# Adding epsilon to two variances on GpSimd instead of VectorE, in an adaLN transformer block on 8 cores

## The chip, the cores and the metric

One Trainium2 chip, 8 cores, each with a batch element of its own. The metric is the device time of the slowest core in microseconds (us). Engines are called by short names: PE (TensorE, the matrix engine), DVE (VectorE), ACT (ScalarE), POOL (GpSimd), SP (SyncE, which here only issues transfers).

## What is computed

Per core x has 1024 rows of 128 values. The block is (reference, cut):

```python
mod = (_silu(c) @ wmod)            # sa, ca, ga, sb, cb, gb
h = _layernorm(x) * (1 + ca) + sa
x = x + ga * attn(h, Wq, bq, Wk, bk, Wv, bv)     # causal, one head
h = _layernorm(x) * (1 + cb) + sb
x = x + gb * ffn(h, W_fc, W_proj)  # relu squared, then a count of spikes
# _layernorm: (x - m) / sqrt(v + 1e-05)
```

## The kernel before

The 1024 rows are 8 tiles of 128, taken in 4 chunks of two tiles (0 to 3). The order of the work on each engine is written out by hand, one list of calls per engine; the engines are tied only by semaphores. Nothing plans or reorders it.

The first norm of a chunk `c` runs like this. DVE (`statistics1`, L811, with the helper `sums`, L800) takes `bn_stats` of the two tiles (L804), `bn_aggr` of each (L807, result `mv`: mean and variance of each tile) and adds epsilon to the two variances (L809, result `var`), a tile of 128 partitions by 2 columns. Each of the five instructions adds 1 to the semaphore `stats1_step[c]`, so the value 4 means that the aggregates are there and 5 that epsilon has been added. GpSimd (`deviation1`, L1038) waits for 5 and raises `var` to the power -0.5 (L1040, result `rstd`). For chunks 0 and 1 `deviation1_shifted` (L1042) does the same with `minus` (L1044, the negated means, released at 4), power (L1046) and `back` (L1049, their product) for ScalarE, which normalises these two chunks (L609). Chunks 2 and 3 are normalised on DVE (`normalise1`, L818, result `z`).

Then PE transposes z (step T1, L387). ScalarE and DVE take from it the key (`key`, L618 on ScalarE), its rounded high part (`key_h`, L614) and the low part (`key_l`: on GpSimd for chunks 0 to 2, L1069, on DVE for chunk 3, L823). A query of the chunk (step Q) is three matmuls (L265 to L267, in `three`), which wait for `key_l`.

The lists around the change. DVE: `statistics1(2)`, the half gate a (three instructions, of which `gate_a`, L773, is the last), `statistics1(3)`, `value_weight` (`wv_ga`, L788), `normalise1(2)`, `columns_b`, `gate_bias_row`, `normalise1(3)`, the low part of query 0 (`q_l`, L833), the half gate b (`gate_b`, L783, is its last), the low part of key 3, the low part of query 1. GpSimd: `deviation1_shifted(0)`, `deviation1_shifted(1)`, `deviation1(2)`, `key_low_part(0)`, `deviation1(3)`, `key_low_part(1)`, `key_low_part(2)`, then `x_res`. PE: T1 of chunk 1, the second modulation (L344, L345), query(0), gate b, values 0, T1 of chunk 2, values 1, query(1), T1 of chunk 3, values 2, the scores of tiles 1 and 0, query(2), query(3), the scores of tile 2 and on.

Of the kernel before, what the change touches and what calls it, by code (L numbers as in the profile page):

```python
# [8 lines left out]
ALU = mybir.AluOpType  # L9
# [6 lines left out]
LN_EPS = 1e-5  # L16
# [32 lines left out]
def build(nc, x, w_qk, w_mod_a, w_gate_v, w_mod_b, w_fc_t, w_proj_t, out):  # L49
# [19 lines left out]
    def tiles(c):  # L69
        return range(2 * c, 2 * c + 2)  # L70
# [4 lines left out]
    def rows(c):  # L75
        return slice(2 * c, 2 * c + 2)
# [23 lines left out]
    }  # L100
    ORDER = list(STEPS)
    FILL_BANK = 7


    KEY_LOW_FROM_BANK = [3]
# [3 lines left out]
    with ctx:  # L109
        def sb(name, shape, dt=F32):  # L110
            return ctx.enter_context(nc.sbuf_tensor(name, shape, dt))
# [4 lines left out]
        def sems(name, n=NC):  # L116
            return [sem(f"{name}{i}") for i in range(n)]
# [31 lines left out]
        stats1, mv1 = sb("stats1", [P, NT, 6]), sb("mv1", [P, NT, 2])  # L149
        var1, rstd1 = sb("var1", [P, NT]), sb("rstd1", [P, NT])  # L150
# [11 lines left out]
        x1 = sb("x1", [P, NT, D])  # L162
# [33 lines left out]
        stats1_step, rstd1_ready, z1_ready = sems("stats1_step"), sems("rstd1_ready"), sems("z1_ready")  # L196
# [64 lines left out]
        def _(pe):  # L261
# [55 lines left out]
            def warm_up(n):  # L317
                for _ in range(n):
                    mm(psum[:, FILL_BANK, 0:PAIR], warm[:, 0:P], warm[:, 0:PAIR], start=True, stop=True)  # L319

            def keep_busy(n):
                for _ in range(n):
                    mm(psum[:, FILL_BANK, :], warm[:, 0:P], warm[:, :], start=True, stop=True)  # L323

# [414 lines left out]
        def _(dve):  # L739
            v = nc.vector  # L740
# [59 lines left out]
            def sums(c, src, stats, mv, var, signal):  # L800
                for t in tiles(c):
                    if src is x1:
                        dve.wait_ge(x1_step[t], 2)
                    v.bn_stats(stats[:, t, :], src[:, t, :]).then_inc(signal, 1)  # L804
                for i, t in enumerate(tiles(c)):
                    dve.wait_ge(signal, i + 1)
                    v.bn_aggr(mv[:, t, :], stats[:, t, :]).then_inc(signal, 1)  # L807
                dve.wait_ge(signal, 4)
                v.tensor_scalar_add(var[:, rows(c)], mv[:, rows(c), 1], LN_EPS).then_inc(signal, 1)  # L809

            def statistics1(c):  # L811
                dve.wait_ge(x_loaded[c], 16)
                sums(c, x_in, stats1, mv1, var1, stats1_step[c])
# [55 lines left out]
            def statistics2(c):  # L869
                sums(c, x1, stats2, mv2, var2, stats2_step[c])  # L870
# [154 lines left out]
        def _(pool):  # L1025
            g = nc.gpsimd

            def constants():
# [6 lines left out]
                g.affine_select(out=mask[:, T - P:T], in_=mask[:, T - P:T], compare_op=ALU.is_ge, fill=MASKED,  # L1035
                                base=0, pattern=[[-1, P]], channel_multiplier=1).then_inc(const_step, 1)

            def deviation1(c):  # L1038
                pool.wait_ge(stats1_step[c], 5)
                g.tensor_tensor(rstd1[:, rows(c)], var1[:, rows(c)], minus_half[:, :], ALU.pow).then_inc(rstd1_ready[c], 1)  # L1040

            def deviation1_shifted(c):  # L1042
                pool.wait_ge(stats1_step[c], 4)
                g.tensor_scalar(minus1[:, rows(c)], mv1[:, rows(c), 0], -1.0, None, ALU.mult).then_inc(back1_step[c], 1)  # L1044
                pool.wait_ge(stats1_step[c], 5)
                g.tensor_tensor(rstd1[:, rows(c)], var1[:, rows(c)], minus_half[:, :], ALU.pow).then_inc(rstd1_ready[c], 1)  # L1046
                pool.wait_ge(rstd1_ready[c], 1)
                pool.wait_ge(back1_step[c], 1)
                g.tensor_tensor(back1[:, rows(c)], minus1[:, rows(c)], rstd1[:, rows(c)], ALU.mult)\  # L1049
                    .then_inc(back1_step[c], 1)  # L1050
# [56 lines left out]

            constants()
            deviation1_shifted(0)
            deviation1_shifted(1)  # L1110
            deviation1(2)
            key_low_part(0)
            deviation1(3)
            key_low_part(1)
            key_low_part(2)
# [69 lines left out]
```

## Time and profile before

| | |
|---|---|
| median of three runs | 53.25 us (53.13 to 53.37) |
| the profiled execution's own time | 53.32 us |
| its span on the slowest core, core 3 | 51.5 us |
| spans of the eight cores | 50.0 to 51.5 us |
| busy on core 3: PE, DVE, ACT, POOL | 46.0, 39.5, 30.4, 25.4 us |
| the chain that ended last: PE, DVE, ACT, issue | 83%, 8%, 4%, 1% |

A row of a timeline gives when a group of instructions starts, how long it is from its first start to its last end, the engine, the line, the operation, the tiles written and read with their shape, and how many instructions the group has; in brackets how long the engine stood idle before it and which instruction released it. PEld is PE's loading of weights, which runs ahead of the matmuls. Neighbours on one engine may overlap by some hundredths of a microsecond, as one starts while the one ahead is still writing.

### The profile page before, as it was taken

To read this page: it belongs to the slowest core of one execution; us is meant where nothing else is said; L and a number is where in the kernel's file an instruction comes from. 1 tells how busy PE (TensorE), PEld (TensorE's weight loads), DVE (VectorE), ACT (ScalarE), POOL (GpSimd) and SP (SyncE) were. 2 spreads that over 40 slices of the span, in tenths; PEclk is the share of its full clock that TensorE was granted. 3 is DMA by queue.
4 is the path that set the end of the run, shared out by engine and by line. 5 is a ranking of instruction groups with operands and counts; after the bars stand their busy time and mean duration, and the time that the engine had idled before them with its cause. 6 is when DMAs were issued, how large, how long until landed. Compare 5 with 4: busy or idle time off the path is not lost.

```text
span 51.5 us, 1141 instructions; the slowest of 8 cores (50.0 to 51.5 us)
## 1 busy us (share of the span) xinstructions
PE 46.0 (89%) x347; PEld 42.1 (82%) x347; DVE 39.5 (77%) x157; ACT 30.4 (59%) x73; POOL 25.4 (49%) x50
## 2 busy tenths in 40 slices
PE   4999999799999999999999999999999999996000
PEld 3665379599998998899999989999999999995000
DVE  0045709999999999699997993977999089899930
ACT  0394807696968999979257677483357925800000
POOL 5807180973899000270084969530534892965100
PEclk9999999999999999999999999999999999999998
DMA  0696896000000000000000000000000000006131
GB/s 0 141 267 158 214 272 223 0 0 0 0 13 6 0 0 6 0 0 0 0 0 0 0 13 0 0 0 0 0 0 0 0 6 13 0 1 201 43 111 51
DMA packets 2598, 2.24 MB, mean 44 GB/s; under 512 B 288, under 2 KB 2336, under 8 KB 2592
## 3 DMA queue, kind: packets, MB, share of 16 engines
q1 hardware_dynamic: 1728, 1.57, 11.4%
q10 hardware_dynamic: 864, 0.59, 3.9%
q8 instruction: 3, 0.05, 0.4%
q14 instruction: 3, 0.02, 0.2%
HBM read 1.64 MB, written 0.52 MB: 42 GB/s over the span
## 4 chain that ended last, share of the span: by engine, by line
PE 83%; DVE 8%; ACT 4%; issue 1%
PE psum L440 16%; PE psum L473 10%; PE psum L265 9%; PE psum L267 9%; PE psum L266 9%; PE psum L429 8%; DVE spikes L910 7%; PE psum L319 7%; PE psum L323 6%; PE psum L404 3%; PE psum L448 2%; PE psum L387 2%; ACT z L609 1%; DVE y_out L917 1%; PE psum L329 1%; ACT key_h L614 1%
## 5 line engine op out<-in xcount | busy, mean ns | idle before, releaser
L910 DVE SCALAR_TENSOR_TENSOR spikes<-psum,spikes 128x128 f32<-128x128 f32 x40 | 8.9, 282 | 1.6 <-PE psum L473 1.3
L440 PE MATMUL psum<-values,probs_t 128*128 128x128 f32 x72 | 9.3, 276 | 0.0
L440 PEld LDWEIGHTS psum<-values,probs_t 128*128 128x128 f32 x72 | 8.6, 192 | 0.2 <-issue 0.2
L473 PE MATMUL psum<-wproj_sb,act 128*128 128x128 f32 x64 | 7.6, 275 | 0.0
L473 PEld LDWEIGHTS psum<-wproj_sb,act 128*128 128x128 f32 x64 | 7.4, 192 | 0.0
L662 ACT ACTIVATE relu<-psum 128x512 f32<-128x512 f32 x8 | 4.6, 597 | 3.5 <-PE psum L267 3.2
L633 ACT ACTIVATE probs<-logits,neg_max 128x128 f32<-128x128 f32 (+7 forms) x8 | 6.2, 770 | 0.8 <-DVE neg_max L848 0.8
L848 DVE CUSTOM_DVE_ANT_0 logits<-psum,mask 128x128 f32<-128x128 f32 (+7 forms) x8 | 5.7, 737 | 0.0
L265 PE MATMUL psum<-h_h,wfc_h 128*128 128x256 f32 x16 | 4.9, 303 | 0.0
L429 PE MATMUL psum<-ident,probs 128*128 128x128 f32 x36 | 4.7, 272 | 0.0
L267 PE MATMUL psum<-h_h,wfc_l 128*128 128x256 f32 x16 | 4.5, 282 | 0.0
L266 PE MATMUL psum<-h_l,wfc_h 128*128 128x256 f32 x16 | 4.5, 281 | 0.0
L804 DVE BATCH_NORM_STATS2 stats<-x_in 128x6 f32<-128x128 f32 x8 | 1.9, 281 | 3.3 <-DMA x_in<-x 3.3
L265 PE MATMUL psum<-key_h,q_h 128*128 128x384 f32 (+4 forms) x12 | 4.3, 359 | 0.0
L429 PEld LDWEIGHTS psum<-ident,probs 128*128 128x128 f32 x36 | 4.1, 140 | 0.2
L267 PE MATMUL psum<-key_h,q_l 128*128 128x384 f32 (+4 forms) x12 | 4.1, 343 | 0.0
L266 PE MATMUL psum<-key_l,q_h 128*128 128x384 f32 (+4 forms) x12 | 4.1, 342 | 0.0
L639 ACT ACTIVATE probs_t<-psum 128x384 f32<-128x384 f32 (+3 forms) x7 | 3.1, 449 | 1.5 <-PE psum L429 1.5
L319 PE MATMUL psum<-const-bfloat16-1.0 128*128 128x256 bf16 x15 | 3.4, 415 | 0.8 <-PEq L1178 0.8
L1092 POOL TENSOR_TENSOR spikes<-x,inverse_row 128x128 f32<-128x128 f32 x8 | 3.5, 455 | 1.0 <-DVE x L866 1.0
L1097 POOL TENSOR_TENSOR act<-relu 128x512 f32<-128x512 f32 x3 | 3.1, 1040 | 1.8 <-ACT relu L662 1.8
L323 PE MATMUL psum<-const-bfloat16-1.0 128*128 128x512 bf16 x10 | 3.8, 515 | 0.0
(119 smaller groups left out, 111.3 us busy)
## 6 DMA issues: line engine op xcount, KB each, us to landing
x_in<-x SPq DMA_DIRECT2D x4, 128.0 KB, 4.0
out<-y_out SPq DMA_DIRECT2D x5, 64.0 KB, 1.8
wfc_sb<-w_fc_t SPq DMA_DIRECT2D x1, 256.0 KB, 5.7
wproj_sb<-w_proj_t SPq DMA_DIRECT2D x1, 256.0 KB, 5.8
mod_b_sb<-w_mod_b SPq DMA_DIRECT2D x1, 192.0 KB, 5.1
out<-y_out ACTq DMA_DIRECT2D x3, 64.0 KB, 1.7
qk_sb<-w_qk ACTq DMA_DIRECT2D x1, 129.5 KB, 2.8
mod_a_sb<-w_mod_a ACTq DMA_DIRECT2D x1, 128.0 KB, 3.5
```

The lines of the kernel that those rows point to most:

```text
L265: mm(dst, a_h, b_h, start=True, stop=False)
L266: mm(dst, a_h, b_l, start=False, stop=False)
L267: return mm(dst, a_l, b_h, start=False, stop=True)
L319: mm(psum[:, FILL_BANK, 0:PAIR], warm[:, 0:P], warm[:, 0:PAIR], start=True, stop=True)
L323: mm(psum[:, FILL_BANK, :], warm[:, 0:P], warm[:, :], start=True, stop=True)
L429: last = nc.tensor.transpose(dst[:, i * P:(i + 1) * P], probs[t][:, k * P:(k + 1) * P], ident[:, :])
L440: last = mm(dst[:, 0:D], probs_t[t][:, k, :], values[:, k, :], start=k == 0, stop=k == t)
L473: last = mm(dst[:, i * P:(i + 1) * P], act2[c][:, j, own], wproj_sb[:, j, :], start=j == 0, stop=j == NF - 1)
L633: fn(probs[t][:, :], logits[t][:, :], ACT.Exp, bias=neg_max[:, t:t + 1], scale=-1.0, accum_out=row_sum[:, t:t + 1]).then_inc(soft_step[t], 1)
L662: fn(relu[c][:, 2 * u:2 * u + 2, :].rearrange("p j t -> p (j t)"), bank("FC", c, u), ACT.Relu)\
L848: v.tensor_tensor_reduce(out=masked, in0=score, in1=allowed, scale=-1.0, scalar=FAR, op0=ALU.add, op1=ALU.min, accum_out=neg_max[:, t:t + ...
L910: v.scalar_tensor_tensor(spikes[:, own, :], src, thetas[n], spikes[:, own, :], ALU.is_gt, ALU.add)\
```

## The change

Epsilon of the first norm is added on GpSimd for chunks 2 and 3, by an instruction right ahead of the power that reads it. It waits for 4 on the same semaphore (the aggregates) and raises it to 5; the power's own wait for 5 stays. DVE's addition for these two chunks is gone. Chunks 0 and 1 and the second norm are as before, though `deviation1_shifted` now calls the new function too, which does nothing for them.

```diff
+    EPSILON_ON_POOL = (2, 3)
...
-                dve.wait_ge(signal, 4)
-                v.tensor_scalar_add(var[:, rows(c)], mv[:, rows(c), 1], LN_EPS).then_inc(signal, 1)
+                if src is x1 or c not in EPSILON_ON_POOL:
+                    dve.wait_ge(signal, 4)
+                    v.tensor_scalar_add(var[:, rows(c)], mv[:, rows(c), 1], LN_EPS).then_inc(signal, 1)
...
+            def add_epsilon1(c):
+                if c in EPSILON_ON_POOL:
+                    pool.wait_ge(stats1_step[c], 4)
+                    g.tensor_scalar(var1[:, rows(c)], mv1[:, rows(c), 1], LN_EPS, None, ALU.add).then_inc(stats1_step[c], 1)
+
             def deviation1(c):
+                add_epsilon1(c)
                 pool.wait_ge(stats1_step[c], 5)
...
             def deviation1_shifted(c):
                 pool.wait_ge(stats1_step[c], 4)
                 g.tensor_scalar(minus1[:, rows(c)], mv1[:, rows(c), 0], -1.0, None, ALU.mult).then_inc(back1_step[c], 1)
+                add_epsilon1(c)
                 pool.wait_ge(stats1_step[c], 5)
```

## Rows read from the trace of the kernel before

**Rows 1.** The spans of the cores, with the mean granted clock of TensorE.
```profile
core 0: 50.7 us, clock 1.000
...
core 3: 51.5 us, clock 0.996
...
core 7: 50.4 us, clock 0.980
```

**Rows 2.** The chain that ended last, in order of time (start, us, what).
```profile
9.87 0.44 PE psum L387 x2
```

**Rows 3.** Timeline of core 3, GpSimd, 6 to 14 us (start us, us, engine, line, operation).
```profile
6.43 0.22 POOL L1044 TENSOR_SCALAR minus<-mv 128x2 f32<-128x2 f32 x1 [1.13 <-DVE mv L807]
6.62 0.71 POOL L1046 TENSOR_TENSOR rstd<-var,minus_half 128x2 f32<-128x2 f32 x1
...
7.42 0.19 POOL L1049 TENSOR_TENSOR back<-minus,rstd 128x2 f32<-128x2 f32 x1
...
8.88 0.69 POOL L1040 TENSOR_TENSOR rstd<-var,minus_half 128x2 f32<-128x2 f32 x1 [1.27 <-DVE var L809]
...
9.53 0.72 POOL L1069 TENSOR_TENSOR key_l<-key,key_h 128x256 fp32r<-128x256 f32 x1
...
10.54 0.69 POOL L1040 TENSOR_TENSOR rstd<-var,minus_half 128x2 f32<-128x2 f32 x1 [0.28 <-DVE var L809]
...
11.26 0.73 POOL L1069 TENSOR_TENSOR key_l<-key,key_h 128x256 fp32r<-128x256 f32 x1
...
13.02 0.73 POOL L1069 TENSOR_TENSOR key_l<-key,key_h 128x256 fp32r<-128x256 f32 x1 [1.02 <-ACT key_h L614]
```

**Rows 4.** Timeline of core 3, DVE, 8.3 to 14.3 us.
```profile
8.30 0.30 DVE L807 BATCH_NORM_AGGREGATE mv<-stats 128x2 f32<-128x6 f32 x2
...
9.96 0.30 DVE L807 BATCH_NORM_AGGREGATE mv<-stats 128x2 f32<-128x6 f32 x2
...
10.29 0.17 DVE L809 TENSOR_SCALAR var<-mv 128x2 f32<-128x2 f32 x1
...
10.37 0.28 DVE L788 SCALAR_TENSOR_TENSOR wv_ga<-gate_v_sb,gate_a 128x128 f32<-128x128 f32 x1
...
10.57 0.60 DVE L818 TENSOR_SCALAR z<-x_in,mv,rstd 128x128 f32<-128x128 f32 x2
...
11.41 0.92 DVE L818 TENSOR_SCALAR z<-x_in,mv,rstd 128x128 f32<-128x128 f32 x2
...
13.28 0.62 DVE L783 SCALAR_TENSOR_TENSOR gate_b<-size_b,sign_b 128x128 f32<-128x128 f32 x1
...
13.82 0.47 DVE L823 SCALAR_TENSOR_TENSOR key_l<-psum,scale_a,key_h 128x256 fp32r<-128x256 f32 x1
```

**Rows 5.** Timeline of core 3, ScalarE, the key of chunk 1.
```profile
10.72 0.47 ACT L618 ACTIVATE key<-psum,scale_a 128x256 f32<-128x256 f32 x1
```

**Rows 6.** Timeline of core 3, loads of PE's weights, 10 to 15 us.
```profile
10.48 0.19 PEld L265 LDWEIGHTS psum<-key_h,m_h 128*128 128x128 f32 x1
...
12.17 0.19 PEld L265 LDWEIGHTS psum<-key_h,m_h 128*128 128x128 f32 x1
...
14.14 0.19 PEld L267 LDWEIGHTS psum<-key_h,m_l 128*128 128x128 f32 x1
...
14.35 0.19 PEld L265 LDWEIGHTS psum<-key_h,m_h 128*128 128x128 f32 x1
...
14.57 0.19 PEld L267 LDWEIGHTS psum<-key_h,m_l 128*128 128x128 f32 x1
...
14.74 0.19 PEld L265 LDWEIGHTS psum<-key_h,q_h 128*128 128x128 f32 x1
```

**Rows 7.** Timelines of two other cores: core 0 (GpSimd, DVE), then core 7 (PE's loads).
```profile
8.43 0.73 POOL L1069 TENSOR_TENSOR key_l<-key,key_h 128x256 fp32r<-128x256 f32 x1
...
8.49 0.81 DVE L773 SCALAR_TENSOR_TENSOR gate_a<-size_a,sign_a 128x128 f32<-128x128 f32 x1
...
9.72 0.19 PEld L265 LDWEIGHTS psum<-key_h,m_h 128*128 128x128 f32 x1 [0.35 <-POOL key_l L1069]
```

## The prediction

> **What bounds the kernel now.** I read the spans of the cores first, then the chain of waits, then one stretch of the timeline (8 to 15 us) engine by engine, because the change touches four instructions there and nothing later. All times below are on core 3, the one that ends last, unless another is named.
>
> The spans [rows 1]: core 3 takes 51.5 us, cores 0 and 7 take 50.7 and 50.4. The time is that of the slowest core, so the path of core 3 is the one to move; a loss of under 0.8 us on core 0 or under 1.1 us on core 7 does not show.
>
> The chain of waits [rows 2]: at 9.87 TensorE (PE) takes up the transposes of chunk 1, and from there the chain stays on PE for nearly all of the time until its last matmul. So what VectorE (DVE) and GpSimd (POOL) do after 9.87 counts only where PE waits for it. In the loads of PE's weights [rows 6] the reader can see the rhythm, one load each 0.12 us, and where it breaks: after the load at 14.14 the next should come at 14.26 and comes at 14.35 (0.09 late), and after the one at 14.57 the next should come at 14.69 and comes at 14.74 (0.05 late). These two small waits, 0.14 us together, are all that this stretch could give, and they are also a cushion: a delay of PE that arises earlier, at 12.17, is swallowed up to 0.14. A delay at 10.48 is not, because everything that makes these two waits hangs on PE's work right after it.
>
> What makes the wait at 14.35 is worth following back. The load waits for DVE's low part of key chunk 3, 13.82 + 0.47 = 14.29 [rows 4], and 0.06 us of signalling. Ahead of that on DVE stands gate_b, 13.28 with 0.62 us, though wv_ga, the same operation on another pair of SBUF tiles, takes 0.28. Its end, 13.90, lies 0.15 behind the end of GpSimd's key_l at 13.02 + 0.73 = 13.75 [rows 3]. The same is seen on the pair of z of chunk 3: 0.92 us at 11.41, where the pair of chunk 2 takes 0.60; it ends at 12.33, 0.34 behind the end of key_l at 11.26 + 0.73 = 11.99. So DVE is held by a large GpSimd operation that runs beside it, and two places in its order are set by GpSimd's key_l, not by what DVE did before. That decides what a DVE slot saved at 8.6 or 10.3 is worth.
>
> **Part 1: DVE loses two additions.** Each is 0.17 us (the one at 10.29) [rows 4]. On the engine they overlap with the next by 0.08, but the addition also waits for the aggregate ahead of it. Chunk 3: the aggregates end at 9.96 + 0.30 = 10.26, and without the addition wv_ga could start 0.08 ahead of that, at 10.18 in place of 10.37: DVE gains 0.19. Chunk 2: the same reasoning gives between 0 and 0.19; I take 0 for it, since the next operation waits for a result of PE. Where does the 0.19 go? wv_ga now overlaps GpSimd's key_l of chunk 0 (part 2: until 10.36) and so may end at 10.51 by the 0.15 above, in place of 10.65. Then z of chunk 2 starts at 10.43 in place of 10.57, but PE takes its transposes in order, after work that keeps it busy. The first place that is late next is z of chunk 3, and that is set by GpSimd. So the saved slot is worth nothing there: the price of part 1 is 0, covered by PE's own queue and by key_l.
>
> **Part 2: GpSimd gains two additions.** Price of one: `minus`, the same kind of instruction on the same shape and the same strided input, takes 0.22 us (at 6.43) [rows 3]. After it the power must wait for the addition's semaphore. The distance for that on the same engine: the power at 6.62 ends at 7.33, `back`, which needs it, starts at 7.42: 0.09. Its start: 0.08 after DVE's result (addition ends 10.46, power starts 10.54).
>
> Chunk 2: the aggregates end at 8.30 + 0.30 = 8.60, so the addition runs 8.68 to 8.90 and the power starts at 8.99; before it was 8.88. Everything behind it on GpSimd moves by 0.11. Queued behind the new wait is key_l of chunk 0: it starts 0.04 ahead of the power's end (9.57 to 9.53), so now 9.64, end 10.36. Who waits for it: PE's query(0), loaded at 10.48. With 0.06 of signalling it could load from 10.42. Before, 10.31 was enough. So 0.11 of a cover of 0.17 is used, and 0.06 is left: nothing shows.
>
> Chunk 3: the aggregates end at 10.26, the addition runs 10.34 to 10.56, the power 10.65 to 11.34, in place of 10.54 to 11.23. Queued behind it is key_l of chunk 1. Before, this was not released by the power but by ScalarE's key, 10.72 + 0.47 = 11.19 [rows 5], and 0.07; it starts at 11.26. Now it starts at 11.34 - 0.04 = 11.30 and ends at 12.03: 0.04 later, not 0.11. PE's query(1), loaded at 12.17, could load from 12.09: still covered. z of chunk 3 ends 0.34 behind key_l, at 12.37 in place of 12.33, and DVE reaches gate_b at 13.32 in place of 13.28. There it is held until 13.75 + 0.15 = 13.90, as before, because key_l of chunk 2 is started by ScalarE (its releaser in the row) and not by anything that has moved. From 13.82 on DVE is where it was.
>
> Bounds of the one price that the trace does not show directly, an addition on GpSimd: from below DVE's own 0.17 (an instruction more can't make GpSimd's queue shorter, so a gain is excluded), from above the power itself, 0.69, the dearest operation on this shape (at 8.88) [rows 3]. I take 0.22, from the nearest row. What decides is 0.28: from there query(0) starts late (0.22 + 0.06).
> The Trainium skill, GPSIMD Engine Reference, Engine selection, sends elementwise work to the Vector engine and calls GpSimd about twice as slow on two inputs, about even on one. Twice DVE's 0.17 would be 0.34, and the sum by it +0.06 us at query(0) in place of 0; the row of `minus`, 0.22, is closer to the rule's second half.
>
> **Sum.** Parts 1 and 2 on core 3: 0. The profiled execution took 53.32 us around a span of 51.5; the median of the three runs is 53.25, 0.07 less, and the runs spread from 53.13 to 53.37. Forecast: 53.25.
>
> **Rivals.**
> A. The power of chunk 3 is held by DVE. Before, the power starts 0.03 ahead of z of chunk 2 (10.54 and 10.57) and neither is held. Now it comes in the midst of it: z runs 10.43 to 11.03, the power is issued at 10.65. If it must wait for the end of the pair, it loses 0.38: it ends at 11.72, key_l runs 11.68 to 12.41, and query(1) loads at 12.47 in place of 12.17, 0.30 late. The cushion takes 0.14: +0.16, time 53.41. For it: DVE is held twice in this stretch by a GpSimd operation that came first, so the reverse is plausible. Against it: no row has a GpSimd operation lengthened, and a power on two columns a row reads next to nothing.
> The Trainium skill, SBUF — State Buffer, Who interferes with whom, says that the two engines share a port pair which whoever issues first keeps for its whole instruction, the other blocking fully; by that this rival would happen. The rows of z (0.92) and gate_b (0.62) agree for a DVE that comes second; none here has GpSimd second.
> B. Slower: the addition on GpSimd is dear. Place: between the aggregates and key_l of chunk 0. At the upper bound of 0.69 the addition runs 8.68 to 9.37, the power 9.46 to 10.15, key_l 10.11 to 10.83, query(0) loads at 10.89: +0.41. For chunk 3 the addition can start only at 10.79, key_l ends at 12.95, query(1) loads at 13.01 in place of 12.58: +0.43 more, of which 0.14 is swallowed. Sum +0.70, time 53.95. It decides from 0.28 on, and shows as slower from about 0.48 (0.27 us at query(0) and above). Against it: the row of `minus` at 0.22.
> C. A little faster: z of chunk 3 gets ahead of key_l of chunk 1, or gate_b ahead of that of chunk 2. Then DVE is 0.3 us earlier and both waits of PE vanish: -0.14, time 53.11. Against it: z would have to start before 11.30, but its input is ready at 11.34.
> D. Faster: the collision of core 0. There gate_a starts at 8.49, 0.06 after key_l at 8.43, and takes 0.81 where the like of it takes 0.28 [rows 7]. The change moves key_l later, behind gate_a: that core gains up to 0.53. It is worth something only where the slowest core of a run has this order of events. On core 3 key_l starts at 9.53, well behind the end of gate_a. Time 52.72 if it did.
> A milder form of B sits on core 7: there PE did wait for key_l (0.35 idle, released by it [rows 7]), so the 0.11 goes through in full. That core has 1.1 us to spare; were the slowest core like it, 53.36.
>
> **How the numbers follow.** Forecast 0.58 (53.1 to 53.4, core 7's form within it); A 0.14; B 0.10; C 0.10; D 0.08. The measurement tells about 0.5%, 0.27 us, from no change. A at +0.16 and C at -0.14 lie within it. So faster is D and a sliver of C, 0.09; slower is B and a sliver of A and of the forecast, 0.14; the same 0.77. The range takes in C and A with the 0.12 by which the runs spread on either side, and the cheaper part of B: 53.0 to 53.6. Outside lie D and the dear part of B.
>
> **What would show it.** In the profile after: GpSimd's addition at 0.22 and the power of chunk 2 some 0.11 later against the aggregates; key_l of chunk 0 ending about 0.06 nearer to PE's load of query(0), with that load still in PE's rhythm; the power of chunk 3 at 0.69 (rival A falls) or its key_l over 0.3 late (A holds); z of chunk 3 ending 0.34 behind key_l again; gate_b ending 0.15 behind key_l of chunk 2 again, and PE's waits of 0.09 and 0.05 still there. The prediction is wrong if PE idles ahead of query(0) or query(1), or if the two waits near 14.4 vanish.

## The result, and the profile after

The changed kernel is slower: 53.81 us as the median of 14 runs, against 53.29 for 14 runs of the kernel before, and the ratio is 1.0073 (95% interval 1.0046 to 1.0100). Some executions of either kernel fall into a disturbed state in which one or more cores are about 1 to 3 us longer: every ratio here is of the other executions, where the changed kernel has a median of 53.60, while the times "outside" (below) are of all.

The forecast was 53.25, no change, with a range of 53.0 to 53.6. The profile after shows at once that the loss isn't where the prediction looked. The page's head of the kernel after, whose own time is 53.60:

```profile
span 51.4 us, 1141 instructions; the slowest of 8 cores (50.5 to 51.4 us)
## 1 busy us (share of the span) xinstructions
PE 46.0 (90%) x347; PEld 42.1 (82%) x347; DVE 39.5 (77%) x155; ACT 30.5 (59%) x73; POOL 25.9 (50%) x52
...
PE 83%; DVE 8%; ACT 4%; issue 1%
```

The span is 51.4, not longer than before (51.5 [rows 1]). But the time is 2.2 us above the span, where before it was 53.32 - 51.5 = 1.8. That difference, "outside" from here on, is the time of a run less the longest span among its eight cores. It has a value for every run, and it hardly scatters: over the 14 runs of the kernel after it lies between 2.12 and 2.28, median 2.23.

Inside the span the slowest core is now core 7, and by luck it takes up the transposes of chunk 1 at 9.88, where core 3 did so at 9.87 [rows 2], so the two can be laid side by side. GpSimd of core 7 after:

```profile
8.69 0.23 POOL L1043 TENSOR_SCALAR var<-mv 128x2 f32<-128x2 f32 x1 [0.78 <-DVE mv L808]
9.01 0.71 POOL L1048 TENSOR_TENSOR rstd<-var,minus_half 128x2 f32<-128x2 f32 x1
9.68 0.73 POOL L1078 TENSOR_TENSOR key_l<-key,key_h 128x256 fp32r<-128x256 f32 x1
10.37 0.26 POOL L1043 TENSOR_SCALAR var<-mv 128x2 f32<-128x2 f32 x1
10.72 0.71 POOL L1048 TENSOR_TENSOR rstd<-var,minus_half 128x2 f32<-128x2 f32 x1
11.39 0.73 POOL L1078 TENSOR_TENSOR key_l<-key,key_h 128x256 fp32r<-128x256 f32 x1
13.03 0.73 POOL L1078 TENSOR_TENSOR key_l<-key,key_h 128x256 fp32r<-128x256 f32 x1 [0.92 <-ACT key_h L615]
```

The additions (L1043) take 0.23 and 0.26 us, on core 7 as on the others (0.23, and 0.25 or 0.26). The second one isn't started by the aggregates (ready at 9.92 + 0.30 = 10.22) but waits in GpSimd's order for key_l of chunk 0, which ends at 10.41. The power of chunk 2 starts at 9.01 in place of 8.88 [rows 3], key_l of chunk 0 ends at 10.41 in place of 10.25, key_l of chunk 1 at 12.12 in place of 11.99. VectorE of the same core:

```profile
9.92 0.30 DVE L808 BATCH_NORM_AGGREGATE mv<-stats 128x2 f32<-128x6 f32 x2
10.14 0.42 DVE L789 SCALAR_TENSOR_TENSOR wv_ga<-gate_v_sb,gate_a 128x128 f32<-128x128 f32 x1
10.48 0.59 DVE L820 TENSOR_SCALAR z<-x_in,mv,rstd 128x128 f32<-128x128 f32 x2
...
11.46 0.99 DVE L820 TENSOR_SCALAR z<-x_in,mv,rstd 128x128 f32<-128x128 f32 x2
...
13.41 0.50 DVE L784 SCALAR_TENSOR_TENSOR gate_b<-size_b,sign_b 128x128 f32<-128x128 f32 x1
13.84 0.47 DVE L825 SCALAR_TENSOR_TENSOR key_l<-psum,scale_a,key_h 128x256 fp32r<-128x256 f32 x1
```

wv_ga is now held by key_l of chunk 0 (0.42 where it took 0.28 [rows 4]); gate_b ends at 13.91 in place of 13.90. And the loads of PE's weights:

```profile
10.49 0.19 PEld L266 LDWEIGHTS psum<-key_h,m_h 128*128 128x128 f32 x1
...
12.19 0.19 PEld L266 LDWEIGHTS psum<-key_h,m_h 128*128 128x128 f32 x1
...
14.36 0.19 PEld L266 LDWEIGHTS psum<-key_h,m_h 128*128 128x128 f32 x1
...
14.75 0.19 PEld L266 LDWEIGHTS psum<-key_h,q_h 128*128 128x128 f32 x1
```

Before they stood at 10.48, 12.17, 14.35 and 14.74 [rows 6]. Against the start of the transposes (9.88 and 9.87) that is 0.00, 0.01, 0.00 and 0.00 later. The path has lost nothing.

So what runs after the last instruction has grown. The page doesn't show it, but the trace's record of semaphores does: after its kernel the engines meet in a barrier (each arrival adds to one semaphore), set their shares of the semaphores back to zero, and meet in a second barrier. Below are the arrivals at that barrier semaphore on core 3 and the time in which one engine sets its share back (semaphores 156 to 206), in ns after the end of the span:

```
              first barrier                          resets          second barrier
before (190)  239 274 485 529 553  650  690 724 771   786 to 1101    1642 1676 1714 1759 1782 1880 1919 1953 1999
after  (188)  239 273 485 528 552  649  689 723 770   786 to 1104    1556 1590 1628 1673 1696 2168 2207 2241 2288
```

Two things differ. The second barrier starts 86 ns earlier on core 3 after the change; but in both kernels it starts near 1560 ns on some cores and near 1640 on others, so this is no mark of the change. The other is one step: from the fifth arrival to the sixth of the second barrier it is 98 ns before and 472 ns after, 0.37 us more. All eight cores show it, and in their mean the last arrival comes 0.30 us later. The number in brackets is how many instructions VectorE's program has; the page's first table, which leaves out waits and the like, counts 157 and 155 of them.

### The profile page after: what moved, and what is told of

Its sections match the earlier page's. It is cut to its first block, busy times and chain, and to the rows that moved or that the text cites. A ratio compares the mean times of both kernels' runs of the same rounds, so it can differ in the third digit from the quotient of the medians.

```text
span 51.4 us, 1141 instructions; the slowest of 8 cores (50.5 to 51.4 us)
## 1 busy us (share of the span) xinstructions
PE 46.0 (90%) x347; PEld 42.1 (82%) x347; DVE 39.5 (77%) x155; ACT 30.5 (59%) x73; POOL 25.9 (50%) x52
## 3 DMA queue, kind: packets, MB, share of 16 engines
HBM read 1.64 MB, written 0.52 MB: 42 GB/s over the span
## 4 chain that ended last, share of the span: by engine, by line
PE 83%; DVE 8%; ACT 4%; issue 1%
PE psum L441 16%; PE psum L474 10%; PE psum L266 9%; PE psum L268 9%; PE psum L267 9%; PE psum L430 8%; DVE spikes L912 7%; PE psum L320 7%; PE psum L324 5%; PE psum L405 3%; PE psum L388 2%; PE psum L449 2%; ACT z L610 1%; PE psum L330 1%; DVE y_out L919 1%; ACT key_h L615 1%
## 5 line engine op out<-in xcount | busy, mean ns | idle before, releaser
L1089 POOL TENSOR_TENSOR wfc_l<-wfc_sb,wfc_h 128x512 fp32r<-128x512 f32 x1 | 1.3, 1297 | 4.9 <-ACT wfc_h L605 4.9
```

## The experiments

Theories. Outside-V: the loss lies outside the span and comes from VectorE's program being two instructions shorter. Outside-G: the same, from GpSimd's being two longer. Path: it lies in the stretch from 9 to 15 us after all. The programs before have 190 instructions on VectorE and 78 on GpSimd, after 188 and 80. The diffs leave out where new tiles and semaphores (`spare`, `blank`) are made.

**The kernel before once more.** No edit.

> The kernel before, unchanged, to learn what lies between its time and its span in every run. In the profiled execution before that was 53.32 - 51.5 = 1.8 us, in the one after 53.60 - 51.4 = 2.2 us, with spans that are equal to 0.1 us. Theory 'outside': the loss of the change lies outside the span; here every run shows 1.8 us outside and a ratio of 1.000. Theory 'path': the loss lies on PE's path in the stretch from 9 to 15 us, and 1.8 against 2.2 was the scatter of two executions; here the part outside varies from run to run between 1.8 and 2.2.

Measured: ratio 0.9995 (0.9961 to 1.0028), outside 1.86 (1.83 to 1.92 in 11 runs). The 33 runs of the kernel before beside it gave 1.88 (1.82 to 1.94), against 2.12 to 2.28 after the change: the two don't overlap. The difference of 1.8 and 2.2 is no scatter.

**Both engines add.**

```diff
                 if src is x1 or c not in EPSILON_ON_POOL:
                     ...
+                else:
+                    dve.wait_ge(signal, 4)
+                    v.tensor_scalar_add(spare[:, rows(c)], mv[:, rows(c), 1], LN_EPS).then_inc(spare_step, 1)
```

> The changed kernel, but VectorE keeps its two additions as well (into a tile that nothing reads): VectorE's program is as long as before (190 instructions in its queue), GpSimd's is two longer (80 in place of 78). Theory 'outside, by GpSimd's longer program': 2.2 us outside the span, ratio 1.007. Theory 'outside, by VectorE's shorter program': 1.8 us outside, ratio 1.000. Theory 'path by GpSimd's later power': 1.8 us outside, the span 0.3 to 0.4 us longer, ratio 1.007.

Measured: ratio 1.0007 (0.9970 to 1.0045), outside 1.89. GpSimd does all that the change asks of it, VectorE does its own work too, and the loss is gone. Outside-G and path fall.

**Nobody adds.**

```diff
-                dve.wait_ge(signal, 4)
-                v.tensor_scalar_add(var[:, rows(c)], mv[:, rows(c), 1], LN_EPS).then_inc(signal, 1)
+                if src is x1 or c not in (2, 3):
+                    dve.wait_ge(signal, 4)
+                    v.tensor_scalar_add(var[:, rows(c)], mv[:, rows(c), 1], LN_EPS).then_inc(signal, 1)
...
-                pool.wait_ge(stats1_step[c], 5)
-                g.tensor_tensor(rstd1[:, rows(c)], var1[:, rows(c)], minus_half[:, :], ALU.pow).then_inc(rstd1_ready[c], 1)
+                pool.wait_ge(stats1_step[c], 4)
+                g.tensor_tensor(rstd1[:, rows(c)], mv1[:, rows(c), 1], minus_half[:, :], ALU.pow).then_inc(rstd1_ready[c], 1)
```

This leaves epsilon out for chunks 2 and 3.

> The kernel before without any addition for chunks 2 and 3: the power reads the variance itself, so epsilon is left out there. VectorE's program is two shorter (188), GpSimd's as before (78). Theory 'outside, by VectorE's shorter program': 2.2 us outside the span, ratio 1.007 though work was taken away. Theory 'outside, by GpSimd's longer program': 1.8 us outside, ratio 1.000 or a little under. Theory 'path': no loss, ratio 0.998 to 1.000, since the power comes earlier by 0.2 us and PE has at most 0.14 us to gain.

Measured: ratio 1.0092 (1.0054 to 1.0130), outside 2.25. Work is taken away, none is added anywhere, and the kernel is slower by as much as after the change.

**Two spare additions at the end of GpSimd's list.**

```diff
             gate_output(5)
+            for c in (2, 3):
+                g.tensor_scalar(spare[:, rows(c)], mv1[:, rows(c), 1], LN_EPS, None, ALU.add).then_inc(spare_step, 1)
```

> The kernel before, with two spare additions at the very end of GpSimd's list (into a tile that nothing reads), long after anything waits for GpSimd. VectorE 190, GpSimd 80. Theory 'outside, by GpSimd's longer program': 2.2 us outside the span, ratio 1.007, without any step of the norm touched. Theory 'outside, by VectorE's shorter program' and theory 'path': ratio 1.000, 1.8 us outside.

Measured: ratio 1.0039 (1.0003 to 1.0076), outside 1.91. GpSimd's longer program doesn't bring the 0.35 outside. The ratio is a little above what was expected, through longer spans (mean of the longest 51.49 against 51.26); why two additions that nobody waits for would do that, or whether it is chance, was not followed.

**The length of VectorE's program.** The next runs put memsets of one column ahead of everything on VectorE, which waits there for x (3.3 us on core 3 before). `n` of them, here on the changed kernel:

```diff
+            for i in range(n):
+                if i:
+                    dve.wait_ge(blank_step, i)
+                v.memset(blank[:, :], 0.0).then_inc(blank_step, 1)
             statistics1(0)
```

> The changed kernel with one spare memset of one column on VectorE ahead of everything, where it waits 3.3 us for x anyway: its program has 189 instructions, GpSimd's 80. Theory 'length': what is outside the span hangs on how many instructions VectorE's program has; 188 gave 2.23 us, 190 gave 1.88, so 189 gives one or the other and tells on which side the step is (ratio 1.000 or 1.007). Theory 'absence': it is the additions themselves that are missed (something between chunks 2 and 3 and the end); then 2.2 us outside and 1.007.

Measured with n = 1, 189 instructions: ratio 0.9996 (0.9960 to 1.0032), outside 1.87.

> The changed kernel with two spare memsets of one column on VectorE ahead of everything, in its wait for x: 190 instructions, as before the change, and epsilon added on GpSimd. Theory 'length': 1.88 us outside the span, ratio 1.000, and what is left of the difference is the change's own worth on the path, within 0.1 us. Theory 'absence': 2.2 us outside, ratio 1.007.

Measured with n = 2, 190 instructions: ratio 1.0008 (0.9975 to 1.0041), outside 1.86. The change as it stands, with two instructions that do nothing, costs nothing. The additions are not missed as such ("absence" falls), and the change's own worth on the path is 0 within 0.2 us either way.

The kernel without the additions of chunk 1 too (the diff of "nobody adds", with `(1, 2, 3)` and the power of chunk 1 reading the variance as well), 187 instructions:

> The kernel without additions for chunks 1, 2 and 3 (epsilon is left out there, the power reads the variance): VectorE's program has 187 instructions, GpSimd's 78. Theory 'length, one unlucky value': 187 is past it, 1.9 us outside the span and a ratio of 1.000 or a little under. Theory 'length, a step': everything under 190 has 2.2 us outside, ratio 1.007 or more. Theory 'absence': each addition missed costs 0.18 us, so 0.54 us more outside, 2.4 us.

Measured: ratio 1.0054 (1.0011 to 1.0098), outside 2.19. So it isn't one unlucky value. The barriers show no late step here (the last arrival on core 3 is at 1994 ns), so here the loss lies behind the last recorded arrival.

The kernel before with n = 1, 191 instructions:

> The kernel before with one spare memset of one column on VectorE ahead of everything: 191 instructions. Theory 'length, a step': 1.88 us outside the span as with 190, ratio 1.000. Theory 'length, one unlucky value or a pattern': 191 may differ from 190 either way, to 2.2 us outside or to less than 1.88. Theory 'absence': 1.88 us, ratio 1.000.

Measured: ratio 1.0033 (0.9993 to 1.0073), outside 2.09. It isn't a step at 190 either. The resets of semaphores 156 to 206 now run from 1157 to 1452 ns, where they ran from 786 to 1101.

The kernel before with n = 2 and n = 6, 192 and 196 instructions:

> The kernel before with two spare memsets of one column on VectorE ahead of everything: 192 instructions in its program. So far 187, 188, 189, 190 and 191 gave 2.19, 2.23, 1.87, 1.87 and 2.09 us outside the span. Theory 'a hold of about 0.37 us at one place of VectorE's stream, counted from its start': with each instruction more it falls one instruction earlier in what the program runs after the kernel; at 191 it fell ahead of VectorE's resets of semaphores, so at 192 it falls earlier still, in the barrier ahead of them, and is seen there as a step of one arrival that is about 0.37 us late; 2.0 to 2.3 us outside unless the other engines are waited for there. Theory 'even or odd, or by fours': 1.87.

> The kernel before with six spare memsets ahead of everything: 196 instructions. Theory 'a hold at one place of the stream': it falls near the end of the kernel's own list or in the first events after it; if VectorE waits for others there it is hidden and 1.87 us are outside the span; a reading over 2.23 would speak against the theory. Theory 'by fours': as 192.

Measured: 192 gave 1.98 outside (1.85 to 2.12), ratio 1.0019 (0.9950 to 1.0087). The late step that was expected in the first barrier isn't there; the hold is again ahead of the resets, which start at 1246 ns on core 3 and at 1278 or 1279 on four other cores, 0.46 and 0.49 us later than before. 196 gave 1.78 outside, but in only two runs, whose longest spans were 52.7 and 52.9, where those of the kernel before have a mean of 51.3; its ratio of 1.0258 (1.0111 to 1.0406) says nothing of the kernel. So 196 was also run on the changed kernel:

> The changed kernel with eight spare memsets of one column on VectorE ahead of everything: 196 instructions in its program. With 196 the kernel before showed 1.78 us outside the span, in two runs whose spans were 52.7 and 52.9, so that nothing could be said of its time. Theory 'a hold at one place of the stream, hidden here': 1.8 to 1.87 us outside, spans as before (51.3), ratio 0.998 to 1.000. Theory 'the hold has moved into the kernel's own end': 1.8 us outside but spans 0.1 to 0.4 us longer, ratio 1.002 to 1.007.

Measured with n = 8, 196 instructions: ratio 0.9983 (0.9951 to 1.0015), outside 1.86. Hidden, and no better than 189 or 190. There is no length here that beats the kernel before.

> The changed kernel with five spare memsets ahead on VectorE: 193 instructions. The hold fell ahead of VectorE's resets at 191 (start at 1.16 us after the span's end in place of 0.79) and at 192 (1.25). Theory 'a hold at one place of the stream': at 193 it falls earlier again, the resets start at most 0.5 us late, 1.9 to 2.1 us outside, ratio 1.000 to 1.004. Theory 'by fours': as 189, with 1.87 us outside and the resets at 0.79.

Measured with n = 5, 193 instructions: ratio 1.0041 (1.0006 to 1.0076), outside 2.21. "By fours" falls. The place was forecast rightly as earlier again, but not the cost, 1.9 to 2.1: the hold fell into the first barrier, where all engines wait for it. Core 3 again:

```
              first barrier                             resets
after  (193)  238 272 484 528 551 1023 1061 1095 1142   1166 to 1480
```

The step from the fifth arrival to the sixth is 472 ns, as it was in the second barrier with 188.

**All additions gone, length kept.** "Nobody adds" with two memsets ahead, 190 instructions:

> The kernel without the additions of chunks 2 and 3 on either engine (epsilon is left out there, the power reads the variance), with two spare memsets on VectorE ahead of everything so that its program has 190 instructions. Theory 'length': 1.87 us outside, and the ratio of 1.009 that the same kernel gave with 188 goes back to 1.000. Path: the two waits of PE give at most 0.14 us, ratio 0.997 to 1.000. Theory 'absence': 1.009 again.

Measured: outside 1.90, ratio 1.0016 (0.9918 to 1.0114). The interval is wide, as the ratio rests on four runs; but the time outside is plain, since the kernel without additions gave 2.25 with 188.

The lengths together (medians of time less longest span, us):

| VectorE's instructions | 187 | 188 | 188 (after) | 189 | 190 | 191 | 192 | 193 | 196 |
|---|---|---|---|---|---|---|---|---|---|
| outside | 2.19 | 2.25 | 2.23 | 1.87 | 1.88 | 2.09 | 1.98 | 2.21 | 1.86 |
| where the hold is seen | behind the last arrival | second barrier | second barrier | 0.01 us in the second barrier | nowhere | ahead of the resets | ahead of the resets | first barrier | nowhere |

The first 190 is the kernel before; the others with 190, with 78 to 82 instructions on GpSimd, gave 1.86 to 1.91. Read from right to left, with fewer instructions the hold comes later in what runs after the kernel: in the first barrier with 193, ahead of the resets with 192 and 191, in the second barrier with 188, behind the last arrival with 187. With 189 a rest of it shows: the sixth arrival of the second barrier comes 108 to 110 ns after the fifth on all cores, where it is 98 or 99 with 190 before the change. That is what a hold at a fixed place of VectorE's stream does.

What it costs is known by measurement only. With 187, 188 and 193 it costs 0.31 to 0.37 us. With 191 and 192 the resets start 0.37 and up to 0.49 us late, yet the last recorded arrival is no later than before (1907 and 1952 ns on core 3, 1999 before), and the 0.21 and 0.10 us that they cost lie behind it; why 192 costs less than 191 isn't shown. With 189, 190 and 196 it costs nothing, perhaps because VectorE would have waited there itself.

The Trainium skill, Runtime: NRT & Kernel Launch, Instruction fetch mechanics, says that an engine's instructions are read in blocks of 16 KiB, 256 instructions, and that crossing a boundary is mostly hidden. The times outside agree with 189, 190 and 196 instructions and not with the others. Such reads are in the traces. The lists of DMA queues of two pages have these lines, the first of the kernel before, the second of the changed kernel with 196 instructions:

```profile
q14 instruction: 3, 0.02, 0.2%
...
q14 instruction: 4, 0.03, 0.2%
```

The reads of this queue inside the span have 8192 bytes each, half of what the skill states, and the measurement decides. The fourth one follows the length of VectorE's program as the hold does. With 196 instructions it starts 0.56 to 0.85 us ahead of the span's end; with 193, 1.62 to 1.64 us behind it; with 192, 1.73 to 2.04; with 191, 1.81 to 1.95 on seven cores; and with 187 to 190 none is recorded. It starts 0.5 to 0.8 us after the late resets or the late arrival, so the hold is not the wait for this transfer. That the hold belongs to the crossing of such a boundary is likely from this, but how it arises stays open.

**Where the cover on the path ends.** A second addition on GpSimd ahead of each, with VectorE at 190:

```diff
                     pool.wait_ge(stats1_step[c], 4)
+                    g.tensor_scalar(spare[:, rows(c)], mv1[:, rows(c), 1], LN_EPS, None, ALU.add).then_inc(spare_step[c - 2], 1)
+                    pool.wait_ge(spare_step[c - 2], 1)
                     g.tensor_scalar(var1[:, rows(c)], mv1[:, rows(c), 1], LN_EPS, None, ALU.add).then_inc(stats1_step[c], 1)
```

> The changed kernel with two spare memsets ahead on VectorE (190 instructions), and with one more addition on GpSimd ahead of each of the two (0.22 us and 0.09 us of signalling, so 0.31 us more each). This asks where the cover on the path ends. Theory of the prediction: 0.06 us of cover is left at query(0), so it loads 0.25 us late; for chunk 3 the power comes 0.62 us later, key_l of chunk 1 ends at 12.65, query(1) is 0.29 us later again and 0.14 of that is swallowed: 0.40 us in all, ratio 1.0075, 1.87 us outside and the span 0.4 us longer. Theory 'the path has more room than the profile shows': ratio 1.000 to 1.002.

Measured: ratio 1.0223 (1.0111 to 1.0334), of three runs; outside 1.88, longest spans 52.4 to 52.7. One of the three longest is of a core with a granted clock of 0.957, so the size of the loss isn't well known. The profile is of another execution, of 55.70 us; its core 5, with a span of 52.1, takes up the transposes at 9.80 and shows the waits (PE's loads, then GpSimd, then VectorE):

```profile
10.68 0.19 PEld L268 LDWEIGHTS psum<-key_h,m_h 128*128 128x128 f32 x1 [0.19 <-POOL key_l L1086]
...
12.68 0.19 PEld L268 LDWEIGHTS psum<-key_h,m_h 128*128 128x128 f32 x1 [0.24 <-POOL key_l L1086]
...
14.64 0.19 PEld L270 LDWEIGHTS psum<-key_h,m_l 128*128 128x128 f32 x1
15.22 0.19 PEld L268 LDWEIGHTS psum<-key_h,m_h 128*128 128x128 f32 x1 [0.39 <-DVE key_l L827]
```

```profile
13.21 0.73 POOL L1086 TENSOR_TENSOR key_l<-key,key_h 128x256 fp32r<-128x256 f32 x1 [0.58 <-ACT key_h L617]
13.89 1.48 POOL L1103 TENSOR_TENSOR x_res<-x_in,bias_row 128x256 f32<-128x256 f32 x2
...
13.92 0.86 DVE L786 SCALAR_TENSOR_TENSOR gate_b<-size_b,sign_b 128x128 f32<-128x128 f32 x1
14.70 0.47 DVE L827 SCALAR_TENSOR_TENSOR key_l<-psum,scale_a,key_h 128x256 fp32r<-128x256 f32 x1
```

query(0) loads at 10.68 and query(1) at 12.68, both released by GpSimd's key_l: the cover is gone, as forecast. Against the start of the transposes query(0) is 10.68 - 9.80 = 0.88, before 10.48 - 9.87 = 0.61: 0.27 later (forecast 0.25). But query(3) loads 15.22 - 9.80 = 5.42 after it, before 14.35 - 9.87 = 4.48: 0.94 later, where 0.40 was forecast. gate_b is the reason. It now starts at 13.92, just behind the start of x_res at 13.89, and so is held by that GpSimd operation (0.86, where it took 0.62 [rows 4]). The expectation's sum had DVE catch up at gate_b, which holds only while gate_b starts ahead of x_res. The other cores bear this out: on cores 3, 4 and 7 gate_b starts 0.02 to 0.03 behind x_res and takes 0.85 to 0.87, on cores 0, 1 and 6 it starts 0.02 ahead of it and takes 0.29. On cores 3 and 4 query(3) is 0.95 and 0.99 later against the transposes than it was on the same cores before.

## Why the prediction was wrong

Point by point, by its own steps.

**What bounds the stretch, and what a DVE slot is worth (0): right.** The ends that the prediction hung on GpSimd's key_l came out so: z of chunk 3 ends at 12.45, 0.33 behind key_l (forecast 0.34); gate_b at 13.91, 0.15 behind the next key_l, 13.76 (forecast 0.15). wv_ga ends at 10.56, 0.15 behind key_l of chunk 0.

**GpSimd's additions (0.22 each): nearly.** They took 0.23 and 0.26, and the two powers behind them 0.71 in place of 0.69. The power of chunk 2 was forecast 0.11 later, and it is 0.12 against the start of the transposes. key_l of chunk 1 was forecast to end at 12.03 and ends at 12.12: the second addition started 0.03 later, as it waited for key_l of chunk 0, took 0.04 more than the 0.22, and the power 0.02 more than the 0.69. The margins at query(0) and query(1) were put at 0.06 and 0.08; with 0.06 us of signalling they came out at 10.49 - 10.47 = 0.02 and 12.19 - 12.18 = 0.01. Nothing shows, but it was closer than the prediction said.

**Rival A (the power of chunk 3 is held by z): fell.** The power starts at 10.72 in the midst of z (10.48 to 11.07) and takes 0.71, as the power of chunk 2 does with no z beside it. The rule of the Trainium skill, SBUF — State Buffer, Who interferes with whom, agrees with the rows for a DVE that comes second (wv_ga's 0.42, gate_b's 0.50); for this power, which comes second beside z, the trace shows no blocking. **B (a dear addition): fell**, 0.26 at most against the 0.28 from which it would have counted. Its milder form is there: on cores 2 and 5 PE waits 0.44 and 0.34 us for key_l at query(0). Their spans are 50.7 and 50.9, so it didn't set the time. **C** did not come about: PE's two waits are still there (14.36 and 14.75). **D**'s collision is gone from core 0 and seen on no other (gate_a takes 0.29 on all eight cores, where core 0 had 0.81), but core 0 had 0.8 us to spare, and the time gained nothing.

**The step that failed** is in the sum: "The profiled execution took 53.32 us around a span of 51.5". The 1.8 us between the two were taken as the same before and after, and no rival touched them. They are what changed: 1.88 before, 2.23 after, 0.35 us of a loss of 0.0073 x 53.29 = 0.39. The rest, 0.04, is below what the runs can tell. PE's loads in the stretch came as forecast to 0.01 us; the loss lay in the term that was carried over unchanged without a reason. By it the median of all runs, 53.81, is outside the range of 53.0 to 53.6, and the 0.14 given to "slower" rested on rivals that did not bring the loss.

The loss is not a price of adding on GpSimd, nor of the semaphore on which the power waits for the addition. It belongs to the number of instructions in VectorE's program, and one idle memset (189) or two (190) take it away.

## What to carry to other kernels

When a change of a few instructions moves the time and the span doesn't move, subtract the longest span from the time of each run first: that number scatters by 0.1 us where the times scatter by 0.5, and it tells an effect of the program's length from one of the work. Before a small edit is judged good or bad, try it with one or two idle instructions added to the engine whose program it shortens or lengthens; here that alone was worth 0.7%, more than any of the steps that the edit was about. And where a cover ends, the loss can be larger than what exceeds it: with 0.31 us more on GpSimd for each of two chunks the path lost 0.94 us on core 5, because a late DVE operation fell behind another of GpSimd's.

## What the runs showed that was not expected

- Taking two instructions from an engine can make a kernel slower by 0.35 us with all spans equal (2.25 against 1.88 us outside the span, ratio 1.0092).
- The hold is 0.37 us long in three places: the step of one arrival is 472 ns in place of 98 in the second barrier with 188 instructions and in the first with 193 (466 to 472 over its cores), and with 191 the resets start 0.37 us late. With 192 they start 0.46 to 0.49 us late, which no run explains.
- GpSimd is held by DVE too, if little. Core 6 of the kernel with two additions each, GpSimd and DVE:

```profile
8.67 0.82 POOL L1056 TENSOR_TENSOR rstd<-var,minus_half 128x2 f32<-128x2 f32 x1
9.46 0.84 POOL L1086 TENSOR_TENSOR key_l<-key,key_h 128x256 fp32r<-128x256 f32 x1
...
8.63 0.29 DVE L776 SCALAR_TENSOR_TENSOR gate_a<-size_a,sign_a 128x128 f32<-128x128 f32 x1
...
9.46 0.26 DVE L791 SCALAR_TENSOR_TENSOR wv_ga<-gate_v_sb,gate_a 128x128 f32<-128x128 f32 x1
9.63 1.01 DVE L822 TENSOR_SCALAR z<-x_in,mv,rstd 128x128 f32<-128x128 f32 x2
```

The power that starts 0.04 behind gate_a takes 0.82 and not 0.71, the key_l that starts with wv_ga 0.84 and not 0.73. No row of the trace from which the prediction was made shows that. Another execution of the kernel before has such a row: on its core 7 key_l starts 0.08 behind gate_a and takes 0.81.
